# Two residual sums moved to VectorE, and PSUM banks shared out anew

## What was changed

Before, ScalarE copied y (and ret) out of PSUM, scaled the copy's two tiles by rstd, and GpSimd added x (or x1). Now VectorE makes both residual sums in one operation per tile, reading PSUM, and the PSUM bank is free only when the sum is done. The misc banks go from two to three, and the banks of first-pass scores from three to two, so that unit n waits for the maxima of unit n-2 and no longer n-3.

```diff
+MISC_BANKS = 3
-T_LN2_STATS, T_LN2_NORM, T_X1 = 68, 70, 69
+T_LN2_STATS, T_X1 = 68, 70
-T_LN4_STATS, T_LN4_NORM, T_OUT, T_STORE = 94, 96, 96, 98
+T_LN4_STATS, T_OUT, T_STORE = 94, 96, 97
...
-        misc = [... f"misc{i}" ... for i in range(2)]
-        smax = [... f"smax{i}" ... for i in range(3)]
+        misc = [... f"misc{i}" ... for i in range(MISC_BANKS)]
+        smax = [... f"smax{i}" ... for i in range(2)]
...
 (GpSimd)
-                        pool.wait_ge(yn_ready, b.count(2, 2))
-                        nc.gpsimd.tensor_tensor(x1[b.four][:, :, :], xin[b.eight][:, :, :], yn[b.two][:, :, :],
-                                                ALU.add).then_inc(x1_ready, 1)
...
-                        nc.gpsimd.tensor_tensor(outb[b.two][:, :, :], x1[b.four][:, :, :], retn[b.two][:, :, :],
-                                                ALU.add).then_inc(out_ready, 1)
...
 (ScalarE)
                         mean_squares(1, b, misc[...])
-                        copy(y[b.two] ..., misc[slot % 2][:, 0:256]).then_inc(y_ready, 1)
-                        scale_rows(1, b, yn[b.two], y[b.two], yn_ready)
...
                         mean_squares(3, b, misc[...])
-                        copy(ret[b.two] ..., misc[slot % 2][:, 0:256]).then_inc(ret_ready, 1)
-                        scale_rows(3, b, retn[b.two], ret[b.two], retn_ready)
...
 (VectorE)
+            def add_scaled(dst, src, k, b, base):
+                for t in range(2):
+                    last = nc.vector.scalar_tensor_tensor(
+                        out=dst[:, t, :], in0=src[:, 128 * t:128 * t + 128], scalar=rstd[k][b.two][:, t:t + 1],
+                        in1=base[:, t, :], op0=ALU.mult, op1=ALU.add)
+                return last
...
+                    b = st.batch(slot, T_X1)
+                    if b:
+                        dve.wait_ge(rstd_step[1], b.count(2, 2))
+                        add_scaled(x1[b.four], misc[J_Y % MISC_BANKS], 1, b, xin[b.eight]).then_inc(x1_ready, 1)
+                    b = st.batch(slot, T_OUT)
+                    if b:
+                        dve.wait_ge(rstd_step[3], b.count(2, 2))
+                        if b.has(2):
+                            dve.wait_ge(stored[b.two], b.turns_of(2, 16, 2))
+                        add_scaled(outb[b.two], misc[J_RET % MISC_BANKS], 3, b, x1[b.four]).then_inc(out_ready, 1)
...
-                            S = smax[(UNITS * b.index + n) % 3][:, :]
+                            S = smax[n % 2][:, :]
...
 (TensorE: what frees a misc bank)
-                         J_Y: (y_ready, 1, 1), ... J_RET: (ret_ready, 1, 1)}
+                         J_Y: (x1_ready, 1, 1), ... J_RET: (out_ready, 1, 1)}
...
-                            if n >= 3 or bm.has(1):
-                                pe.wait_ge(max_done, bm.count(UNITS, n - 2))
+                            if n >= 2 or bm.has(1):
+                                pe.wait_ge(max_done, bm.count(UNITS, n - 1))
```

More of the change, by code:

```diff
@@ L87 @@
 assert (T_EXP + UNIT_SLOT[GROUP_UNITS] - T_MAX) % SLOTS == 0
+assert SLOTS % MISC_BANKS == 0
 assert len({t % SLOTS for t in MISC_JOBS}) == len(MISC_JOBS)
@@ L168, in sem @@
             return ctx.enter_context(nc.semaphore(name))
-        misc = [ctx.enter_context(nc.psum_tensor(f"misc{i}", [128, BANK], F32)) for i in range(2)]
-        smax = [ctx.enter_context(nc.psum_tensor(f"smax{i}", [128, BANK], F32)) for i in range(3)]
+        misc = [ctx.enter_context(nc.psum_tensor(f"misc{i}", [128, BANK], F32)) for i in range(MISC_BANKS)]
+        smax = [ctx.enter_context(nc.psum_tensor(f"smax{i}", [128, BANK], F32)) for i in range(2)]
         sexp = [ctx.enter_context(nc.psum_tensor(f"sexp{i}", [128, BANK], F32)) for i in range(2)]
@@ L222, in sandwich_kernel @@
         oT = [sb(f"oT{i}", [128, 256]) for i in range(2)]
-        y = [sb(f"y{i}", [128, 2, 128]) for i in range(2)]
-        yn = [sb(f"yn{i}", [128, 2, 128]) for i in range(2)]
         x1 = [sb(f"x1{i}", [128, 2, 128]) for i in range(4)]
@@ L230, in sandwich_kernel @@
         lpT = [sb(f"lpT{i}", [128, 2, 2, 128]) for i in range(2)]
-        ret = [sb(f"ret{i}", [128, 2, 128]) for i in range(2)]
-        retn = [sb(f"retn{i}", [128, 2, 128]) for i in range(2)]
         outb = [sb(f"outb{i}", [128, 2, 128]) for i in range(2)]
@@ L292, in sandwich_kernel @@
         y_ps = sem("y_ps")
-        y_ready = sem("y_ready")
-        yn_ready = sem("yn_ready")
         x1_ready = sem("x1_ready")
@@ L303, in sandwich_kernel @@
         ret_ps = sem("ret_ps")
-        ret_ready = sem("ret_ready")
-        retn_ready = sem("retn_ready")
         out_ready = sem("out_ready")
@@ L313, in m_view @@
         def m_view(slot):
-            return misc[slot % 2][0:MROWS * 2 * HEADS, 0:64].bitcast(BF16)
+            return misc[slot % MISC_BANKS][0:MROWS * 2 * HEADS, 0:64].bitcast(BF16)
         block = ctx.enter_context(nc.Block())
@@ L412, in _ @@
                         rstd_of(1, b)
-                    b = st.batch(slot, T_X1)
-                    if b:
-                        pool.wait_ge(yn_ready, b.count(2, 2))
-                        pool.wait_ge(x_loaded[b.eight], b.turns_of(XRING, 16))
-                        nc.gpsimd.tensor_tensor(x1[b.four][:, :, :], xin[b.eight][:, :, :], yn[b.two][:, :, :],
-                                                ALU.add).then_inc(x1_ready, 1)
                     b = st.batch(slot, T_LN3_STATS)
@@ L468, in mean_squares @@
                                          ).then_inc(mv_ready[k], 1)
[L470 to L473, removed]
             for st in steps():
@@ L491, in _ @@
                             act.wait_ge(v_ps, b.count(1, -1))
-                        copy(xT[b.two][:, :], misc[slot % 2][:, 0:256]).then_inc(xT_ready, 1)
+                        copy(xT[b.two][:, :], misc[slot % MISC_BANKS][:, 0:256]).then_inc(xT_ready, 1)
                     b = st.batch(slot, J_QK)
@@ L497, in _ @@
                             act.wait_ge(spilled[b.two], b.turns_of(2, 16, 2))
-                        copy(parts[b.two][:, 0::3, :], misc[slot % 2][:, :].rearrange("p (a n) -> p a n", a=2)
+                        copy(parts[b.two][:, 0::3, :], misc[slot % MISC_BANKS][:, :].rearrange("p (a n) -> p a n", a=2)
                              ).then_inc(hi_ready, 1)
@@ L513, in _ @@
                             last = copy(vaug[b.four][rows, :, :, 16 * ab:16 * ab + DK],
-                                        misc[slot % 2][rows, 0:256].rearrange("p (s h d) -> p s h d", s=STRIPS, d=DK))
+                                        misc[slot % MISC_BANKS][rows, 0:256].rearrange("p (s h d) -> p s h d", s=STRIPS, d=DK))
                         last.then_inc(v_ready, 1)
@@ L539, in _ @@
                             act.wait_ge(y_ps, b.count(1, -1))
-                        copy(oT[b.two][:, :], misc[slot % 2][:, 0:256]).then_inc(oT_ready, 1)
+                        copy(oT[b.two][:, :], misc[slot % MISC_BANKS][:, 0:256]).then_inc(oT_ready, 1)
                     b = st.batch(slot, J_Y)
@@ L543, in _ @@
                         act.wait_ge(y_ps, b.count(1, 1))
[L544 to L552, removed]
-                        scale_rows(1, b, yn[b.two], y[b.two], yn_ready)
+                        mean_squares(1, b, misc[slot % MISC_BANKS])
                     b = st.batch(slot, J_X1T)
@@ L558, in _ @@
                             act.wait_ge(z_ps, b.count(1, -1))
-                        copy(x1T[b.two][:, :], misc[slot % 2][:, 0:256]).then_inc(x1T_ready, 1)
+                        copy(x1T[b.two][:, :], misc[slot % MISC_BANKS][:, 0:256]).then_inc(x1T_ready, 1)
                     b = st.batch(slot, J_Z)
@@ L568, in _ @@
                         for t in range(2):
-                            last = nc.scalar.activation(u[b.two][:, t, :], misc[slot % 2][:, GATES * t:GATES * t + GATES],
+                            last = nc.scalar.activation(u[b.two][:, t, :], misc[slot % MISC_BANKS][:, GATES * t:GATES * t + GATES],
                                                         ACT.Tanh, scale=rstd[2][b.two][:, t:t + 1])
@@ L576, in _ @@
                             act.wait_ge(ret_ps, b.count(1, -1))
-                        copy(lpT[b.two][:, :, :, :].rearrange("p t a n -> p (t a n)"), misc[slot % 2][:, :]
+                        copy(lpT[b.two][:, :, :, :].rearrange("p t a n -> p (t a n)"), misc[slot % MISC_BANKS][:, :]
                              ).then_inc(lpT_ready, 1)
@@ L581, in _ @@
                         act.wait_ge(ret_ps, b.count(1, 1))
[L582 to L590, removed]
-                        scale_rows(3, b, retn[b.two], ret[b.two], retn_ready)
+                        mean_squares(3, b, misc[slot % MISC_BANKS])
                     for n in range(UNITS):
@@ L689, in _ @@
                         nc.vector.tensor_tensor(rest[b.two][:, :, :],
-                                                misc[J_QK % 2][:, :].rearrange("p (a n) -> p a n", a=2),
```

(21 more changed lines are left out.)

## The computation

```python
x = x + _layernorm(_L0_attn_ref(_layernorm(x), w_qkv, w_o))
x = x + _layernorm(_L0_ffn_ref(_layernorm(x), Wq, routers, leaf_keys, leaf_values, Wout_w, Wout_b))
# attention: 16 heads of 8, causal softmax(q k / sqrt(8)) v, then w_o
# ffn: gate = sigmoid(x Wq' routers'), 256 leaf probabilities as products along
#      8 levels of a binary tree, leaf_prob @ leaf_values, then Wout_w and Wout_b
```

## Where the time went without the edit

| | |
|---|---|
| median of 3 runs | 549.31 us (548.17 to 551.5) |
| the profiled execution, its own time | 551.2 us |
| its span in the profile | 549.4 us |
| granted TensorE clock, mean | 0.97 |
| busy in the stretch 200 to 300 us: PE, VectorE, ScalarE, GpSimd | 96%, 86%, 90%, 37% |
| chain that ended last, whole span: PE, VectorE, issue, ScalarE, GpSimd | 52%, 24%, 11%, 6%, 1% |

### Profiler output for the unedited kernel

How to read it: one execution, slowest core, us unless ns; L and a number is a source line. 1 busy time by engine, 2 the same in 40 slices (tenths; PEclk the granted TensorE clock), 3 DMA queues, 4 the chain that set the end, 5 groups by cost and what they waited for, 6 DMA issues and landing times.

```text
span 549.4 us, 23650 instructions
## 1 busy us (share of the span) xinstructions
PE 483.0 (88%) x9075; PEld 327.8 (60%) x9075; DVE 416.6 (76%) x1468; ACT 437.2 (80%) x1226; POOL 180.8 (33%) x402
## 2 busy tenths in 40 slices
PE   1457789899999999999999999999999999999963
PEld 1335555566666666666666666666666666666652
DVE  4346677888888888888888898888888888886331
ACT  1322588888899998889898888999888988888843
POOL 6100012233333333333333333333333333233342
PEclk9998799999999999999999999999999999999966
DMA  2033333333333233333323333333333333210000
GB/s 67 29 112 103 94 118 101 101 100 96 103 106 109 87 96 110 110 99 109 102 85 113 102 95 107 110 98 93 101 110 108 102 94 109 87 46 13 12 10 28
DMA packets 59585, 49.10 MB, mean 89 GB/s; under 512 B 11090, under 2 KB 53330, under 8 KB 59474
## 3 DMA queue, kind: packets, MB, share of 16 engines
q1 hardware_dynamic: 53138, 46.81, 28.1%
q10 hardware_dynamic: 6336, 0.79, 0.9%
HBM read 30.02 MB, written 16.78 MB: 85 GB/s over the span
## 4 chain that ended last, share of the span: by engine, by line
PE 52%; DVE 24%; issue 11%; ACT 6%; DMA 3%; SPq 2%; POOL 1%; ACTq 1%; DVEq 0%; POOLq 0%
PE misc L778 21%; PE smax L778 12%; PE pvps L778 7%; DVE mx L728 5%; PE sexp L778 4%; DVE mx L735 4%; PE misc L908 2%; PE misc L924 2%; PE misc L872 2%; DVE onorm L763 2%; DVE mx L731 2%; DVE mx L723 1%; DVE mv L650 1%; ACT probs L598 1%; DVE mrest L751 1%
## 5 line engine op out<-in xcount | busy, mean ns | idle before, releaser
L598 ACT ACTIVATE probs<-sexp 128x512 f32<-128x512 f32 x320 | 191.9, 604 | 10.3 <-PE sexp L778 5.9
L778 PE MATMUL smax<-kd,qs 48*64 48x256 bf16 (+3 forms) x2048 | 126.9, 236 | 0.0
L778 PE MATMUL sexp<-qs,kd 51*64 51x256 bf16 (+3 forms) x2048 | 123.3, 231 | 0.0
L778 PE MATMUL pvps<-probs,vaug 128*32 128x256 f32 (+3 forms) x2048 | 96.1, 305 | 0.0
L723 DVE TENSOR_REDUCE mx<-smax 128x2 f32<-128x512 f32 x128 | 85.4, 667 | 11.3 <-PE smax L778 11.1
L395 POOL TENSOR_TENSOR rstd<-vare,neghalf 128x2 f32<-128x2 f32 x128 | 88.9, 695 | 10.0
L778 PE MATMUL sexp<-identb,mask 64*64 64x256 bf16 (+1 forms) x640 | 87.8, 271 | 4.9 <-ACT probs L598 1.9
L778 PE MATMUL smax<-mask,identb 64*64 64x256 bf16 (+1 forms) x640 | 88.8, 274 | 3.5 <-DMA qs<-spill 3.5
L778 PEld LDWEIGHTS sexp<-qs,kd 51*64 51x64 bf16 x2048 | 86.2, 108 | 0.0
L778 PEld LDWEIGHTS smax<-kd,qs 48*64 48x64 bf16 x2048 | 85.5, 110 | 0.5
L728 DVE TENSOR_REDUCE mx<-smax 128x2 f32<-128x384 f32 x128 | 70.4, 550 | 16.1 <-PE smax L778 16.0
(11 more groups left out here) (106 smaller groups left out, 1025.5 us busy)
## 6 DMA issues: line engine op xcount, KB each, us to landing
spill<-parts SPq DMA_DIRECT2D x32, 384.0 KB, 2.7
kd<-spill SPq DMA_DIRECT2D x64, 96.0 KB
qs<-spill SPq DMA_DIRECT2D x64, 96.0 KB
xin<-in_L_attn_x_dram SPq DMA_DIRECT2D x32, 128.0 KB, 2.5
kd<-spill SPq DMA_DIRECT2D x64, 64.0 KB
qs<-spill SPq DMA_DIRECT2D x64, 64.0 KB
out_dram<-outb SPq DMA_DIRECT2D x32, 128.0 KB, 1.9
kd<-spill SPq DMA_DIRECT2D x64, 32.0 KB
```

Source lines behind the costliest of these rows:

```text
L598: nc.scalar.activation(probs[b.two][:, n, :], sexp[n % 2][:, :], ACT.Exp, scale=float(DK) ** -0.5).then_inc(exp_done, 1)
L778: return nc.tensor.matmul(dst, lhsT, rhs, start=start, stop=stop, skip_group_check=True)
```

## Forecast, written ahead of the run

The VectorE-TensorE loop was taken to bound the kernel: 1.1 us added less 0.5 back, net 0.6 by 32 batches, 19 us, taken as about 13 for removed waits. Forecast 562 us, between 546 and 573, 0.63 slower.

## On the chip

Change in run time: +1.9%.

The changed kernel takes 561.08 us (median of 4 runs, 558.96 to 564.49), the kernel before 550.4 us in the same session: a ratio of 1.0193, 95% interval 1.0156 to 1.0231. It is slower by about 11 us. The profiled execution has a span of 560.1 us (549.4 before) and a mean granted clock of 0.97 in both; from 200 to 500 us it is 1.00, the 2.4 GHz level, in both.

A forecast was written before the change was run, and what follows sets the result against it.

The forecast's parts named there:

- VectorE's run from the tree's first step to the attention output sets the period: VectorE and TensorE loop, 14.8 us a batch: VectorE shows no idle time there, so lengthening its run should lengthen the period.
- Four multiply-adds add about 1.1 us: VectorE's run gains four 128x128 multiply-adds a batch, priced from a 128-element row of 0.28 us: about 1.1 us.
- The GpSimd sum goes, and gives back 0.5 us: Without the GpSimd sum at 304.04, VectorE's 128x128 tree step takes 0.28 us instead of 0.82: 0.5 us back.
- ScalarE's relief is worth nothing: ScalarE loses two copies and four scalings, but already idles before the tanh, so nothing of that lies on the loop.
- Net 0.6 us by 32 batches, 19 us: Added multiply-adds less the GpSimd sum's return: 0.6 us a batch, by 32 batches 19 us slower, before the discount to 13.
- About 6 us come back, since the third misc bank removes two waits of TensorE: 19 us cut to about 13: TensorE's waits for y's copy (0.2 us a batch) and vaug's (up to 0.5) partly real.
- With two banks of first-pass scores TensorE is tied to the longer run: TensorE's last score unit waits for VectorE's late sums, tying it to the longer run; no separate size given.
- The q/k product waits for the first sum: TensorE's q/k product, coming to y's bank one slot after the sum, now waits for it; no size given.
- The other side: VectorE's wait for the tanh swallows the sums, 528 us: VectorE's 1.3 us wait absorbs the sums, TensorE sets pace, both waits vanish: 0.7 us a batch, 21 us; faster given 0.19.

## Review

### Why the prediction was right, and where it was not

The forecast was 562 us, slower; measured were 561.08. The main cause of the slowdown is that VectorE's work from the first step of the leaf-probability tree to the normalised attention output paces the loop, and that the second residual sum stands in it with nothing given back: its part of that work, from the residue of the q/k split on, grew from 5.72 to 6.24 us. With this sum alone on VectorE the kernel took 562.34 us. Beneath it lies a second limit of the same size. The first residual sum holds the PSUM bank of y, the attention's output product, and TensorE's q/k product waits for that bank 0.76 us a batch: with the first sum alone on VectorE the kernel took 562.53 us. With the first sum on VectorE, its bank freed by a copy, and the second sum left to ScalarE and GpSimd, it took 544.52 us, less than before.

- *VectorE's run from the tree's first step to the attention output sets the period.* Right. The run grew from 11.60 to 12.04 us, the way back through TensorE and the tanh stayed (3.22 and 3.25), and in all eight kernels that were run the way back is 3.2 us. But what lengthens the run need not be work of VectorE: with the first sum alone on VectorE and its bank held, the run was 12.12 us with 0.4 us of idle time in it, for scores and a part of the q/k split that came late.
- *Four multiply-adds add about 1.1 us.* Right in size. One takes 0.344 us and not the 0.28 of the tree step from which its price was taken, but two behind each other overlap: about 0.52 us a sum, 1.04 for both.
- *The GpSimd sum goes, and gives back 0.5 us.* Right. From its start to the next step's, the tree step went from 0.74 to 0.20 us. But the net of the two was read as one sum spread over both, and it is not. The first sum is paid for in full by the tree step: up to the residue of the q/k split VectorE's run went from 5.88 to 5.80 us. The second is paid for by nothing.
- *ScalarE's relief is worth nothing.* Right for the tanh. ScalarE's busy time from 200 to 500 us fell from 270.6 to 233.5 us, and VectorE's wait for the tanh is 26.3 us in both.
- *Net 0.6 us by 32 batches, 19 us.* Too large. The sums and the shorter tree step make 1.04 less 0.54, 0.50 us; the steady growth was 0.45 us, and it holds in the middle only: the 31 steps from the first tree to the last took 443.3 us before and 452.3 after, 9.0 us more.
- *About 6 us come back, since the third misc bank removes two waits of TensorE.* This step failed. With the banks alone changed (three misc, two of first-pass scores) both waits went, waits for maxima came in their place, and the kernel took 548.95 us, a ratio of 0.9983 with an interval that holds 1, at the same period of 14.83 us. The discount made up for the 19 us above, which were too many, so that the forecast came within 1 us is luck.
- *With two banks of first-pass scores TensorE is tied to the longer run.* Not needed for the slowdown: with both sums on VectorE, both of their banks freed by copies, and three banks of first-pass scores as before, the kernel took 560.62 us.
- *The q/k product waits for the first sum.* Named, and left without a price in the sum. With the second sum off VectorE, holding or freeing y's bank is the difference between 562.53 and 544.52 us, 0.64 us a batch. In the changed kernel it is hidden under the second sum, which keeps VectorE busy while the late scores arrive: freeing the bank there took the kernel to 557.65 us, and the intervals of the two overlap. So this limit is one that the forecast's sum left out, and the number came near without it.
- *The other side: VectorE's wait for the tanh swallows the sums, 528 us.* Did not come (and 0.7 us by 32 batches would be 22 us, not 21). The wait is 26.3 us in 20 batches in both kernels. It is part of the return of the loop and not slack: what lengthens the run also moves the tanh.

### What to carry to other kernels

Where two engines hand a loop to and fro, an engine that is idle 14% of the time can still be the one whose every added microsecond lengthens the period: look whether the idle time stands at the return of the loop. When an operation moves to the engine that reads PSUM, ask which bank it now holds, until when, and which product is next in it; a copy of 0.4 us on an engine with slack may be worth keeping for that. Where either of two limits costs the whole by itself, taking away one shows little (557.65 us against 561.08): take away both before a cause is ruled out.

### What the runs showed of the hardware

The two GpSimd sums are alike in size (0.72 and 0.73 us), but only one slowed VectorE. The first runs beside a tree step that reads two tiles of SBUF, which took 0.82 us in place of 0.28 and ended 0.15 us after the GpSimd sum (304.91 and 304.76). The second runs beside maxima that read PSUM alone. Timeline rows of the kernel before:

```profile
308.15 0.28 DVE L731 TENSOR_REDUCE mx<-smax 128x2 f32<-128x128 f32 x1
308.19 0.73 POOL L432 TENSOR_TENSOR outb<-x,retn 128x256 f32<-128x256 f32 x1
308.35 0.54 DVE L728 TENSOR_REDUCE mx<-smax 128x2 f32<-128x384 f32 x1
```

Those maxima take 0.28 and 0.54 us; the means of all such maxima from 200 to 500 us are 0.28 and 0.55. With the first sum moved from GpSimd to VectorE the tree step took 0.28 us, and with it moved back 0.83. This is why the move of the first sum was free and that of the second was not. The Trainium skill, page "SBUF — State Buffer", section "Who interferes with whom", states that a VectorE instruction with two SBUF inputs contends with a GpSimd instruction that reads SBUF, and that one with at most one SBUF input, outside the two-port modes, does not. Its section "Summary: rules for kernel authors" adds that of the two that contend the one issued second is blocked until the first finishes. By that rule, the trace agrees: the GpSimd sum began 0.05 us ahead of the tree step that stood, and the maxima were untouched. The tree step ended only 0.15 us behind that sum, less than its own 0.28, so part of it did not wait.

VectorE's sum takes the same whether y comes from PSUM or from SBUF (x comes from SBUF in both): 344 ns from y's bank in the changed kernel, 345 ns from the copy with y's bank freed. The row of the latter:

```profile
L638 DVE SCALAR_TENSOR_TENSOR x<-y,rstd,xin 128x128 f32<-128x128 f32 x40 | 12.1, 345 | 0.0
```

The Trainium skill, page "VectorE: DVE Perf Modes", section "The TRN2 errata — SBUF-src ops pay a fixed extra latency per instruction", has 120 cycles and the element count for a PSUM source and 58 and the count for an SBUF source; at 128 elements and 0.96 GHz that would be an estimate of 0.26 and 0.19 us. The same section says that the SBUF row comes out below what was measured there, with a fixed part of about 150 cycles: an estimate of 0.29 us for 128 elements. The tree step of that size, with both inputs in SBUF, agrees with the last (0.28 us). The sums differ from all three, and the measurement decides: one price, about 0.34 us, whichever memory y lies in.
